# Transformer block with quantised attention: VectorE takes a step's sums and reciprocals before layer norm statistics and residual additions

**Trace summary.** The page is one execution under the profiler, slowest core; times in us unless marked ns, Lnnn a source line. Parts: engine busy times, 40 slices in busy tenths (PEclk is TensorE's granted clock), DMA queues, the critical chain, the costliest instruction groups (busy, mean ns, idle before and its releaser), DMA issues.

```text
span 3007.0 us, 65750 instructions
## 1 busy us (share of the span) xinstructions
PE 2616.7 (87%) x16476; PEld 1959.6 (65%) x16476; DVE 2101.9 (70%) x4384; ACT 2194.1 (73%) x8062; POOL 2247.3 (75%) x4582
## 2 busy tenths in 40 slices
PE   4668888889888989989888988898998888998888
PEld 3446666666666666766666666666666666666666
DVE  3677777777777777777777777777777777777652
ACT  2477877777777777777777777777778777777752
POOL 1687787877787877778787778787777878777741
PEclk9679999999999999999999999999999999999999
DMA  3232333333333333333333333233333333333311
GB/s 104 50 77 60 78 71 67 74 78 71 67 77 67 74 71 75 65 76 71 67 73 78 69 70 78 60 78 71 73 69 77 69 69 71 79 71 69 64 36 28
DMA packets 617875, 209.88 MB, mean 70 GB/s; under 512 B 548304, under 2 KB 617296, under 8 KB 617296
## 3 DMA queue, kind: packets, MB, share of 16 engines
q1 hardware_dynamic: 612272, 206.65, 32.0%
q10 hardware_dynamic: 5280, 0.41, 0.2%
HBM read 55.99 MB, written 16.78 MB: 24 GB/s over the span
## 4 chain that ended last, share of the span: by engine, by line
PE 38%; ACT 15%; POOL 14%; issue 13%; DVE 11%; DMA 8%; DVEq 1%; ACTq 0%; POOLq 0%; SPq 0%
PE L L450 18%; POOL pn L985 12%; PE L L471 11%; ACT ex L614 9%; DMA pt<-pn 7%; PE L L442 4%; ACT L614 3%; DVE negmax L775 2%; PE S L531 2%; PE O L547 2%; ACT h L649 2%; DVE total L799 1%; DVE bn L903 1%; POOL rstd L999 1%; DVE v L842 1%
## 5 line engine op out<-in xcount | busy, mean ns | idle before, releaser
L985 POOL TENSOR_SCALAR pn<-ex,inv_total,inv_delta 128x128 uint8<-128x128 f32 x4096 | 1856.8, 471 | 608.7 <-DVE inv_total L807 594.8
L614 ACT ACTIVATE ex<-S,shift 128x128 f32<-128x128 f32 x4096 | 1306.3, 396 | 413.1 <-POOL pn L985 391.1
L775 DVE TENSOR_REDUCE negmax<-S 128x8 f32<-128x1024 f32 x512 | 616.3, 1204 | 269.2 <-PE S L531 264.1
L614 ACT ACTIVATION_READ_ACCUMULATOR ex<-S,shift 128x1 f32 x2432 | 566.5, 233 | 13.1 <-issue 13.1
L471 PE MATMUL L<-w,y 128*128 128x256 f32 x2048 | 480.9, 389 | 3.4 <-DVE xb L877 1.7
L471 PEld LDWEIGHTS L<-w,y 128*128 128x128 f32 x2048 | 397.0, 198 | 58.5 <-DVE xb L877 3.1
L450 PE MATMUL L<-hf_hi,w_hi 128*128 128x512 f32 x1024 | 434.0, 424 | 0.8 <-DVE y L872 0.8
L450 PE MATMUL L<-hf_lo,w_hi 128*128 128x512 f32 x1024 | 405.5, 396 | 0.0
L450 PE MATMUL L<-hf_hi,w_lo 128*128 128x512 f32 x1024 | 404.7, 395 | 0.0
L531 PE MATMUL S<-km,qb 32*128 32x256 bf16 x2048 | 210.1, 283 | 161.1 <-ACT ex L614 140.8
L547 PE MATMUL O<-pt,vp 128*32 128x128 f16 x4096 | 219.2, 229 | 134.4 <-DMA pt<-pn 129.2
(11 more groups left out here) (106 smaller groups left out, 4228.6 us busy)
## 6 DMA issues: line engine op xcount, KB each, us to landing
xin<-in_x SPq DMA_DIRECT2D x32, 512.0 KB, 3.7
xr<-in_x SPq DMA_DIRECT2D x32, 512.0 KB, 3.7
xin<-in_ctx SPq DMA_DIRECT2D x32, 512.0 KB, 3.7
out<-xb SPq DMA_DIRECT2D x64, 256.0 KB, 2.2
pt<-pn SPq DMA_TRANSPOSE x512, 3.0
y<-in_ff_w SPq DMA_DIRECT2D x2, 1024.0 KB, 10.3
w<-in_ff_w SPq DMA_DIRECT2D x1, 1024.0 KB, 18.3
ex<-in_a_wq SPq DMA_DIRECT2D x1, 256.0 KB, 3.9
```

The source lines that it names most:

```text
L614: last = act.activation(ex[:, r, h * P:(h + 1) * P], S[:, 2 * r + q, (h % 4) * P:(h % 4 + 1) * P], ACT.Exp, bias=shift[:, r, h:h + 1], sca ...
L775: dve.tensor_reduce(negmax[:, r, :], heads(S[:, 2 * r:2 * r + 2, :].rearrange("p a n -> p (a n)")), AX.X, ALU.max, negate=True).then_inc(m ...
L985: last = pool.tensor_scalar(low[:, h, :, 0], ex[:, r, h * P:(h + 1) * P], inv_total[:, r, h:h + 1], inv_delta[:, 4 * att + 3:4 * att + 4], ...
```

**Starting point.**

| what | before |
|---|---|
| time, median of 3 runs | 3011.2 us (3009.65 to 3015.01) |
| profiled execution: time, span | 3008.86 us, 3007.0 us |
| TensorE (PE) busy | 2616.7 us, 87% |
| GpSimd (POOL) busy | 2247.3 us, 75% |
| ScalarE (ACT) busy | 2194.1 us, 73% |
| VectorE (DVE) busy | 2101.9 us, 70% |
| granted clock of TensorE, mean | 0.961 |
| GpSimd idle until a reciprocal of VectorE | 594.8 us |
| ScalarE idle until a normalisation of GpSimd | 391.1 us |

**Computes.**

```python
def _attn(x, ctx, wq, wk, wv, wo, bo, dq, dk, dv, dw):
    q, k, v = heads(x @ wq), heads(ctx @ wk), heads(ctx @ wv)
    sim = einsum('bhid,bhjd->bhij', _fq(q, dq, 128.0, 8), _fq(k, dk, 128.0, 8)) * SCALE
    attn = softmax(sim, axis=-1)
    out = einsum('bhij,bhjd->bhid', _fq(attn, dw, 0.0, 8), _fq(v, dv, 128.0, 8))
    return out.transpose(0, 2, 1, 3).reshape(b, n, D) @ wo + bo

h1 = _ln(x, ln1_g, ln1_b)
x = _attn(h1, h1, ...) + x
h2 = _ln(x, ln2_g, ln2_b)
x = _attn(h2, context, ...) + x
h3 = _ln(x, ln3_g, ln3_b)
a, g = split(h3 @ ff_w1 + ff_b1, 2)
x = a * gelu(g) @ ff_w2 + ff_b2 + x
```

**Modification.** At the start of a step, VectorE finishes the preceding step: row sums, then late additions of its jobs, then the reciprocals; the layer norm statistics stand at the end of their own step. After the change the reciprocals follow the row sums at once, then come the layer norm statistics of the preceding step, and then its late additions.

```diff
@@ -935,11 +935,11 @@
                     b1, t1 = it.back(t - 1)
                     if b1.has_duo(t1):
                         row_sum(b1, t1)
+                        sum_inverse(b1, t1)
+                    layer_norms(b1, t1)
                     for j in b1.step_jobs(t1):
                         if late(b1, t1, *j):
                             job(b1, *j)
-                    if b1.has_duo(t1):
-                        sum_inverse(b1, t1)
 
                     f, ft = it.ahead(t + 1)
                     if f.has_duo(ft):
@@ -957,7 +957,6 @@
                             cast(b1, kind, arg)
                     for j in jobs[turns:]:
                         job(it, *j)
-                    layer_norms(it, t)
```

**Forecast.** No single engine was taken to bound the place; around steps 0 to 3 the path runs through VectorE and GpSimd. Gains of 1.4 to 1.7 us over 31 or 32 iterations, taken as 48 us, gave 2963 us (2932 to 3000).

**Effect.** Faster: a run takes 2.2% less time than it did.

The changed kernel took 2944.7 us (median of 4 runs, 2938.1 to 2950.9) against 3010.4 us of the kernel before (4 runs beside it). The ratio is 0.9776, with a 95% interval of 0.9754 to 0.9797: 66 us or 2.2% faster.

What follows compares the result with a forecast made beforehand.

Steps and rivals of the forecast that it cites:

- The wait at step 0: GpSimd's 1.39 us idle before step 0's normalisation: the reciprocal can start near 1543.2, not 1545.22, giving 1.3 to 1.4 us.
- The 0.33 us before the preceding normalisation: GpSimd's wait before the normalisation preceding step 0's, its reciprocal standing behind two additions; 0.33 us gained on top.
- The statistics cost nothing where they went: VectorE's statistics, some 2 us, run beside a 3.45 us normalisation; GpSimd reads them only after it, so no cost there.
- That the following steps pass the gain on: After step 0, GpSimd's gain passes through exponentials, normalisations and the transposing DMA to TensorE.
- That it all fits into TensorE's idle time of 2.91 us: TensorE idles 2.91 us at 1558.48 before its product; 1.4 to 1.7 us fit in, and work behind merely starts earlier.
- The size: Whole kernel: 1.4 to 1.7 us over 31 or 32 iterations, 43 to 54 us, taken as 48.
- The way to a slower kernel: Steps 4 and 5: TensorE waits 1 us more than gained for row maximum and low halves; about 3040 us, slower 0.08.

**Why the prediction was right, and short.**

The forecast was 2963 us (2932 to 3000), from a gain of 1.4 to 1.7 us in each of 31 or 32 iterations; measured were 2944.7 us.

**Main cause.** An iteration of the loop has 16 steps, numbered 0 to 15. For each step GpSimd normalises attention weights, and each normalisation waits for a reciprocal that VectorE computes. From step 15 to step 7 of the next iteration these normalisations followed each other with at most 0.5 us of idle time, but for 1.39 us before step 0. (Before steps 8, 12, 13 and 14 GpSimd idles 1.5 to 7.8 us in both kernels.) VectorE took its instructions in the order of the program, and put about 2 us of layer norm statistics and an addition, at step 0 one that waits for TensorE, ahead of the reciprocals of steps 0 and 3. With the new order (reciprocal, statistics, additions) at these two steps alone the kernel gained 44 of the 66 us. With the statistics of step 0 alone put back it lost 54 of the 66, with those of step 3 alone put back 36.

**The wait at step 0.** The forecast said that GpSimd's idle time of 1.39 us there would vanish, for 1.3 to 1.4 us. It did: from the normalisation of step 15 to that of step 0 it is 3.46 us, in place of 4.84. The forecast named both things ahead of the reciprocal, the statistics and an addition, and both had to go: with the statistics alone moved, at all steps, GpSimd still idled 0.90 us there, because the addition waits for TensorE's product; with the reciprocals alone moved ahead of the additions it idled 1.67 us.

**The 0.33 us before the preceding normalisation.** The forecast added this wait of GpSimd, for a reciprocal that stood behind two additions. The idle time there fell from 0.27 us on average to 0.01. The forecast left out another 0.2 us one step before, where a reciprocal also stood behind an addition.

**The statistics cost nothing where they went.** Right at step 0: the normalisation beside them took 3.47 us, against 3.46 before.

**That the following steps pass the gain on.** This is the step that was mis-judged. The forecast named nothing between step 0 and TensorE's wait that could hold GpSimd up. But the reciprocal of step 3 stood behind the next statistics, a wait of 0.34 us that the trace before showed and the sum left out. With the new order at step 0 alone, 1.03 of the 1.41 us won at step 0 came back between the normalisations of steps 2 and 3: GpSimd then idled 0.95 us before step 3, and the normalisation of step 2 took 0.42 us longer. Steps 4 to 8 made up for 0.76 us of that, but the kernel gained 24 us and not the 43 or more that the sum would give. The gain passed on in full only because the same edit also cleared step 3. The forecast did not argue that, so here it was lucky.

**That it all fits into TensorE's idle time of 2.91 us.** Only in part: that wait of TensorE, some 13 us behind the start of step 0's normalisation, is 2.29 us after. The rest came from smaller waits shortly before, among them one of 0.87 us before a product of the scores, which is gone. Over the 37 us around them, gaps over 0.05 us of TensorE summed to 5.3 us per iteration before and to 3.7 us after.

**The size.** The forecast took 1.5 us for each of 32 iterations; measured were 1.92 us in each of the 25 iterations, and some 10 us ahead of them. Three things were not in the sum. The first is the 0.2 us at step 14 named above: the interval from step 13 to 15 is 0.41 us shorter in the full change (11.78 to 11.37), and 0.06 us with the new order at steps 0 and 3 alone. The second comes once, in the first iterations: the moved call also prepares weights there, and the kernels that moved it at all steps, or at all but one, were 4 to 11 us ahead where the 25 iterations begin, while with the new order at steps 0 and 3 alone it was 1.5 us. Which part of that call gave it was not tried. (The first layer norm, at step 4, had no wait to give back in the 25 iterations: GpSimd idled 0.01 us there before.)

The third is the clock of TensorE. Before, the granted clock dropped for a moment behind the long wait in each of 27 iterations of the loop; after, in 13 of them. Two neighbouring iterations of the changed kernel, each from step 0's normalisation on in two stretches of 13 us (stretch, length, busy time of the engines, then the granted clock, PEclk):

```profile
core 0: us, PE busy (x) PEld busy (x) DVE busy (x) ACT busy (x) POOL busy (x), PEclk, DMA share, GB/s
1424.40:1437.40 13.00, 10.72 (x89) 7.92 (x89) 11.68 (x30) 12.03 (x55) 12.64 (x27) 1.00 0.49 113
1437.40:1450.40 13.00, 11.96 (x76) 8.83 (x72) 10.61 (x29) 9.37 (x33) 12.24 (x26) 0.87 0.24 49
1511.70:1524.70 13.00, 10.71 (x88) 7.91 (x88) 11.64 (x30) 12.04 (x55) 12.64 (x28) 1.00 0.48 113
1524.70:1537.70 13.00, 11.62 (x86) 8.98 (x87) 10.87 (x30) 10.20 (x36) 12.24 (x26) 1.00 0.24 50
```

In the first iteration the stretch behind the wait has a granted clock of 0.87, part of it at 1.2 GHz; in the second the clock stays at 1.00, 2.4 GHz, and TensorE gets 86 matmul instructions done, and not 76. What that is worth shows when the 27 iterations of a trace are parted by it (averages in us; in before, step 0 alone, and steps 0 and 3 alone, 1, 3 and 2 iterations with a longer drop are left out):

| kernel | without a drop: iterations | steps 4 to 8 | iteration | with a drop: iterations | steps 4 to 8 | iteration |
|---|---|---|---|---|---|---|
| before | 0 | | | 26 | 25.01 | 88.81 |
| new order at step 0 alone | 7 | 24.16 | 87.72 | 17 | 24.16 | 87.78 |
| new order at steps 0 and 3 alone | 10 | 24.21 | 86.78 | 15 | 25.16 | 87.72 |
| after | 14 | 24.22 | 86.55 | 13 | 25.14 | 87.38 |

In the changed kernel a drop costs 0.83 us, so 14 of 27 iterations without one are 0.43 us of the 1.92; most of the rest, 1.43 us, is there with the drop too (88.81 to 87.38). The table also says what clearing step 3 was worth on top of step 0: 0.94 us where the clock held, and 0.06 us where it dropped. Where it dropped, steps 4 to 8 took back what GpSimd had gained before step 3. With step 0 alone changed the drop cost next to nothing, which fits GpSimd's wait of 0.95 us for the reciprocal of step 3: a drop costs steps 4 to 8 as much in the other kernels. The times of whole executions go the same way: with the new order at steps 0 and 3 alone, two took 2964 us at a mean granted clock of 0.966 and 0.967, and two took 2970 and 2977 us at 0.962. The table is read from one trace of each kernel, and no run changed the clock by itself.

**The way to a slower kernel**, that TensorE in steps 4 and 5 waits longer for the row maxima and for the low halves, did not come: from the normalisation of step 4 to that of step 8 it is 24.66 us after, and 25.05 before. With the clock dropped in both it is 25.14 and 25.01 us, no more than 0.13 us longer.

**What to carry to other kernels.**

On an engine that works in program order, put first what another engine on the critical chain waits for, and work with slack behind it. When a gap on a chain is to be closed, look along the same chain for the next place with the same order, and clear them together: here the reciprocals alone and the statistics alone gave 6 and 18 us, and both together 66. A small wait in a trace says what was left after the larger ones ahead of it, not what it will be when these are gone (0.34 us became 0.95). And when a gap is closed, look at the next engine that may be behind: clearing step 3 was worth 0.94 us per iteration where TensorE kept its clock, and 0.06 us where it did not.

**What the runs showed of the hardware.**

TensorE's clock could be won back without any change to TensorE's work: before, its idle time of 2.9 us was followed by a drop in each of 27 iterations, and after, 2.3 us in 13 of 27. It also dropped in all 27 with the reciprocals alone moved and with the statistics of step 0 put back, where TensorE idled 3.0 us. But the length of the wait does not settle it. With the statistics alone moved the wait was 2.9 us, as before, and the clock dropped in 20 of 27; with those of step 3 put back it was 2.2 us, and the clock dropped in 22. In the changed kernel the wait is 2.29 us on average in iterations with the drop and 2.27 in those without. What else decides was not tried. The Trainium skill, in "TensorE: Matmul & The Clock Gate" (Part 1: The HAM clock gate), names the two clock levels of 1.2 and 2.4 GHz. The trace's records agree, with nothing but 0.5 and 1.0 of the full clock.

An earlier GpSimd met other work of VectorE. The normalisation of step 2 took 3.80 us before and 4.17 after, that of step 1 3.91 and 4.08, which is most of GpSimd's 27 us of additional busy time if it holds in all 32 iterations (0.54 us x 32 = 17 us). The slowed instructions lie mostly beside VectorE's casts of the 8-bit queries, keys and values to 16 bits, with a scaling for the keys: beside these a normalisation instruction took 0.56 to 0.74 us on average in the changed kernel, and 0.45 us where VectorE did nothing. Beside the layer norm statistics the normalisation was not slowed (3.47 us for its eight instructions). The Trainium skill, in "SBUF — State Buffer" (Who interferes with whom), says that casts and tensor_scalar in VectorE's two-port modes take a port pair that GpSimd shares; the trace agrees as far as the overlap goes, and no run here moved the casts alone.
